# Attention on a graph layer: the products of zeros between TensorE's score and maximum banks are left out

## What was changed

The helper that multiplies the zeros, its two calls, the flag that says whether the accumulation is open, and the tile of zeros are taken out.

```diff
-        still = sb("still", [P, 256], BF16)
...
-            pool.memset(still[:, :], 0.0)
...
-            pv_open = False
-
-            def stream_zeros():
-
-                if pv_open:
-                    mm(PVO[:, 0:256], still[:, 0:P], still[:, :], start=False, stop=False)
-
...
-                    stream_zeros()
                     wait(pe, den_act, k - 1)
                     ps = MX[k % 2]
...
-                    stream_zeros()
                     if k == unit_from[group_from[j]]:
                         pe.wait_ge(row_in, 16 * (j + 1))
...
                     m.then_inc(pv_pe, 1)
-                    pv_open = not ends
```

## The computation

```python
x = x + _L0_gnn_ref(adj, _layernorm(x, axis=-1), L0_gnn_W, L0_gnn_b)
...
sx = jnp.einsum('bsh,ndh->bnsd', x, hl_w) + hl_b[None, :, None, :]
q = jnp.einsum('bnsd,neod->bneso', sx, wq)
k = jnp.einsum('bnsd,nod->bnso', sx, wk)
v = jnp.einsum('bnsd,nod->bnso', sx, wv)
scores = jnp.einsum('bnesd,bntd->bnest', q, k) * d ** 0.5 + causal
att = jax.nn.softmax(scores, axis=-1)
qkv = jnp.einsum('bnest,bntd->bnesd', att, v)
```

## The kernel as it stood

| | before |
|---|---|
| time, median of 3 runs (lowest to highest) | 2729.31 us (2728.21 to 2733.56) |
| the profiled execution: time, span | 2728.33 us, 2726.5 us |
| mean granted TensorE clock | 0.859 |
| TensorE matmuls busy | 2003.3 us (73%), 10858 instructions |
| VectorE busy | 1873.8 us (69%) |
| ScalarE busy | 1680.6 us (62%) |
| GpSimd busy | 1616.6 us (59%) |

### One profiled run, no edit

The page is one execution under the profiler, slowest core; times in us unless marked ns, Lnnn a source line. Parts: engine busy times, 40 slices in busy tenths (PEclk is TensorE's granted clock), DMA queues, the critical chain, the costliest instruction groups (busy, mean ns, idle before and its releaser), DMA issues.

```text
span 2726.5 us, 33920 instructions
## 1 busy us (share of the span) xinstructions
PE 2003.3 (73%) x10858; PEld 1022.5 (38%) x10858; DVE 1873.8 (69%) x2739; ACT 1680.6 (62%) x3928; POOL 1616.6 (59%) x1632
## 2 busy tenths in 40 slices
PE   0013857776788787878887788887888788878985
PEld 0002423333444444334443434443444444444432
DVE  6998868775878687867777677867656465645442
ACT  0003636664777667766686666766777577867873
POOL 6675577777776776666564766655776676700000
PEclk9999757986888878988898888987899788988987
DMA  4446564666666646565644656645566456622210
GB/s 94 90 101 147 123 134 103 131 118 133 132 133 134 127 112 141 119 142 127 126 103 105 141 125 127 131 102 109 110 128 132 90 113 126 120 72 65 67 33 19
DMA packets 203208, 305.80 MB, mean 112 GB/s; under 512 B 44596, under 2 KB 103416, under 8 KB 203032
## 3 DMA queue, kind: packets, MB, share of 16 engines
q0 software_dynamic: 51200, 104.96, 26.6%
q1 hardware_dynamic: 151832, 198.68, 25.9%
HBM read 239.48 MB, written 62.95 MB: 111 GB/s over the span
## 4 chain that ended last, share of the span: by engine, by line
PE 41%; DVE 26%; ACT 14%; issue 9%; DMA 6%; SPq 3%; ACTq 0%; DVEq 0%; POOL 0%; POOLq 0%
PE PVO L861 8%; PE MX L818 7%; DVE mx L1053 7%; ACT MX L652 7%; PE G L845 6%; DVE top L999 4%; DVE score L1001 4%; PE PVO L758 4%; ACT probs L641 3%; DVE fetched L1011 3%; PE G L803 2%; DMA k_st<-sx_cols 2%; PE MX L825 2%; PE G L848 1%; DVE score L985 1%
## 5 line engine op out<-in xcount | busy, mean ns | idle before, releaser
L541 POOL DMA_INDIRECT fetched<-table,index x1600 | 1603.8, 1002 | 762.9 <-issue 477.1
L1053 DVE TENSOR_REDUCE mx<-MX 128x1 fp32r<-128x896 f32 (+6 forms) x704 | 719.3, 1025 | 517.9 <-PE MX L825 514.6
L641 ACT ACTIVATE probs<-G 128x512 f32<-128x512 f32 (+1 forms) x1216 | 682.1, 578 | 458.6 <-PE G L845 271.3
L652 ACT ACTIVATE MX<-MX,mx 128x128 f32<-128x128 f32 (+7 forms) x1024 | 735.5, 722 | 202.3 <-DVE mx L1053 198.2
L818 PE MATMUL MX<-k_st,q_st 96*128 96x512 f32 (+3 forms) x1536 | 541.5, 440 | 206.7 <-ACT MX L652 157.6
L845 PE MATMUL G<-q_st,k_st 97*128 97x512 f32 (+3 forms) x1536 | 618.0, 452 | 50.9 <-ACT probs L641 13.2
L758 PE MATMUL PVO<-still 128*128 128x256 bf16 x1438 | 430.7, 299 | 32.1 <-DMA k_st<-sx_cols 32.1
L818 PEld LDWEIGHTS MX<-k_st,q_st 96*128 96x128 f32 x1536 | 289.7, 226 | 305.8 <-ACT MX L652 217.2
L861 PE MATMUL PVO<-probs,v_sb 128*32 128x512 f32 (+3 forms) x3072 | 383.6, 575 | 14.7 <-ACT probs L641 13.7
L845 PEld LDWEIGHTS G<-q_st,k_st 97*128 97x128 f32 x1536 | 301.6, 216 | 111.2 <-ACT probs L641 26.8
L999 DVE MAX8 top<-score 128x8 f32<-128x1024 f32 x256 | 312.6, 1221 | 2.8
(11 more groups left out here) (150 smaller groups left out, 1594.9 us busy)
## 6 DMA issues: line engine op xcount, KB each, us to landing
q_st<-q_cols SPq DMA_DIRECT2D x192, 256.0 KB
adj_t<-in_adj SPq DMA_DIRECT2D x64, 512.0 KB
q_cols<-q_hl SPq DMA_DIRECT2D x64, 512.0 KB
fetched<-table,index POOLq DMA_INDIRECT x1600
rep<-sx_cols SPq DMA_DIRECT2D x256, 64.0 KB
k_st<-sx_cols SPq DMA_DIRECT2D x192, 64.0 KB
sx_cols<-sx_hl SPq DMA_DIRECT2D x16, 512.0 KB, 3.9
xa<-in_x SPq DMA_DIRECT2D x8, 512.0 KB, 7.3
```

The costliest lines, as they stand in the source:

```text
L541: pool.indirect_dma_start(fetched[k % 2][:, r, :], None, table[k // T][:, :], bass.IndirectOffsetOnAxis(ap=index[:, k % IDX, r:r + 1], axi ...
L641: act.activation(probs[k % NP][:, 0:ne * w], gbank("score", k)[:, 0:ne * w], ACT.Exp)\
L652: last = act.activation(MX[k % 2][:, base:base + n_cols], MX[k % 2][:, base:base + n_cols], ACT.Exp, bias=mx[j % 2][:, e, t:t + 1].bitcast ...
L1053: dve.tensor_reduce(mx[j % 2][:, e0:e0 + ne, t], src, AX.X, ALU.max, negate=True).then_inc(mx_dve, 1)
```

## Expected

No single engine was taken to bound the attention stage. About 55 us back from the zeros against 80 to 90 us for a lower clock gave about 30 us more: 2760 us, range 2665 to 2835 us.

## On the chip

New time over old: 1.0416, so slower.

The changed kernel took 2842.00 us (median of 4 runs, 2838.06 to 2846.53) against 2731.43 us for the kernel before in the same comparison: a ratio of 1.0416, with a 95% interval of 1.0385 to 1.0447. It is about 111 us slower. The profiled execution spans 2844.0 us against 2726.5 us; the mean granted clock went from 0.859 to 0.758. Ratios are taken over runs in the chip's faster state, in which all runs here were but one, that of 2965.88 us in the first experiment.

The account below looks back on a forecast made before the run.

Parts of the forecast that it names:

- The forecast that the clock would fall: TensorE's granted clock, mean 0.859 before, falls after less busy stretches; without the zeros more stretches look like that.
- The forecast to about 0.80: The mean granted clock falls to about 0.80, so another 12% of the span, 320 us, runs at half clock.
- The price of half clock: About half of the 320 us lies on TensorE's part of the chain, taking twice as long: some 80 to 90 us.
- The gain: Zeros ahead of score and maximum banks hold about 109 us of the chain; half, about 55 us, comes back.
- The strongest way to the other side: Clock falls only where TensorE starves, stays near 0.86; most chain zeros come back, near 2660 us; chance of faster 0.34.

Follow-up runs that it names:

- the first experiment: The kernel before with its products of zeros 16 columns wide instead of 256, in the same places and number: 2936.98 us, ratio 1.0705.

## Looking back

### Why the prediction was wrong

The forecast was slower, by about 30 us, to 2760 us with a range of 2665 to 2835 us. The kernel was slower by 111 us, at 2842.00 us. The side was right and the size was not.

The main cause of the outcome is TensorE's clock. Without the zeros the mean granted clock fell from 0.859 to 0.758, which is 607 us more of the span at 1.2 GHz instead of 2.4 GHz, and TensorE's score, maximum and value products took longer where the chain ran through them (a score product 508 ns on the mean where it took 452 ns). What shows that the clock is the cause and not the place of the instructions: with all zero products left where they were, but 16 columns wide instead of 256, a zero product held TensorE up as long as before at either clock (about 0.07 us at 2.4 GHz, 0.14 us at 1.2 GHz), the clock fell to 0.746, and the kernel took 2936.98 us where the kernel before took 2721.51 us.

Point by point:

- The forecast that the clock would fall: right. The forecast to about 0.80, which is 320 us more at half clock: this is the step that failed. It was a guess from the zeros' share of TensorE's busy time (430.7 of 2003.3 us) and from a few stretches in which the clock had fallen after 3.2 to 3.8 us of work in 5. The time at half clock grew by 607 us, nearly twice that (about 530 us by the means of several runs of each kernel). No rate was worked out of how often such stretches would come, and the trace of before did not give it: it has stretches without zeros at the full clock as well as at half.
- The price of half clock, 80 to 90 us for 320 us, or about 0.27 us for each: close. The pair with zeros of 16 and of 256 columns ahead of the banks gave 213 us for 724 us, 0.29 for each. By that rate the 607 us cost about 176 us.
- The gain, 55 us of the zeros' 109 us on the chain: about right in size, as 176 us less the 117.5 us by which the spans differ leaves some 60 us; that is a difference of two numbers, one of them by a rate, and was not measured alone. Its reason, that a zero product holds up the products behind it, is borne out: the delay of about 0.07 us each at 2.4 GHz and 0.14 us at 1.2 GHz makes up to 117 us of TensorE's time in the kernel before. How much of that was on the chain is not shown beyond the difference above.
- The strongest way to the other side, with the clock staying near 0.86 since only a long wait brings it down: wrong. In 103 of the 120 falls that follow the first 300 us of the changed kernel, TensorE had not waited 2 us in one piece in the 5 us before. This could have been read ahead: in the kernel before it was 64 of 90 falls. The Trainium skill, on the page "TensorE: Matmul & The Clock Gate", section "A second HAM failure mode: psum-queue depth-cycling", tells of a kernel in which short but frequent pauses between groups of products make the clock swing between its levels. The trace agrees: with the zeros gone the stretches at 1.2 GHz went from 92 to 121, and from 8.4 to 11.4 us on the mean, most of them without a long wait ahead.

Where the zeros stand decides what they cost. The same number of products, 256 columns wide, set in rows of four or five ahead of the products with values, brought the clock back to 0.829, but cost 0.11 us of TensorE's time each at 2.4 GHz and 0.21 us at 1.2 GHz, and the kernel took 2880.72 us. With 16 columns in that place the clock was 0.760 and the time 2871.23 us: of what the columns had cost, the lower clock left a gain of 9.5 us.

Left open: why exactly the clock stops at 0.758, that is, how a trace of before would give the clock of a kernel with less work on TensorE. Nor was it tried why a zero product of 16 columns ahead of the banks holds TensorE up as long as one of 256. That zeros of 16 columns ahead of the banks took 95 us longer than none is accounted for only in part: 117 us more at half clock are worth 34 us, and the zeros held TensorE up by as much as 838 x 0.07 + 599 x 0.14 = 143 us, but how much of that ended on the chain was not measured.

### What to carry to other kernels

Before a filler on TensorE is taken out, read the granted clock and not only the chain: the chain booked 109 us under the zeros, and taking them out lost 111 us. Price a filler by the start-to-start spacing of its neighbours with and without it, and over more than one of them: between a score and a maximum product the delay was 0.02 us at the next product and 0.10 us at the one behind it. And price the clock by its time at the lower level, twice (1 - mean) of the span: here each such microsecond cost about 0.3 us, where TensorE had 41% to 51% of the chain.

### What the runs showed of the hardware

- A product of zeros of 256 columns ahead of a score or maximum bank held the products behind it up by about 0.07 us at 2.4 GHz and 0.14 us at 1.2 GHz, the same as one of 16 columns; one of 512 columns by 0.20 and 0.34 us. In rows of four or five a zero took 0.11 us with 256 columns and 0.02 us with 16 at 2.4 GHz, 0.21 and 0.02 us at 1.2 GHz. What sets the price that 16 and 256 columns share ahead of the banks is not shown by a run.
- In the changed kernel the clock fell without a wait of 2 us in the 5 us ahead, 103 of 120 times, and rose and fell over a hundred times in one execution. TensorE's busy share stayed the same (73% and 74%) while its clock lost 12% (0.859 to 0.758).
